# Row maxima and exponentials of two heads in one instruction each, in a cross-attention kernel

**Profiler page.** The page is one execution under the profiler, slowest core; times in us unless marked ns, Lnnn a source line. Parts: engine busy times, 40 slices in busy tenths (PEclk is TensorE's granted clock), DMA queues, the critical chain, the costliest instruction groups (busy, mean ns, idle before and its releaser), DMA issues.

```text
span 442.3 us, 5450 instructions
## 1 busy us (share of the span) xinstructions
PE 414.6 (94%) x1868; PEld 160.4 (36%) x1868; DVE 271.3 (61%) x477; ACT 220.2 (50%) x434; POOL 83.5 (19%) x95
## 2 busy tenths in 40 slices
PE   6978999999899699999999999999999988989997
PEld 2423453333234243333343433233444433333324
DVE  6444655666576356676675656667665576677256
ACT  3100114656466445656556555565555666556750
POOL 9200200011212010411220111321220204212320
PEclk9895567999999989999999999999999999999999
DMA  7587971029528953229516753358119160111111
GB/s 235 176 189 238 246 228 50 3 85 203 123 89 203 152 159 111 85 100 206 161 42 124 164 139 111 143 148 171 44 39 147 42 143 15 26 27 42 46 59 59
DMA packets 35611, 52.80 MB, mean 119 GB/s; under 512 B 10176, under 2 KB 21696, under 8 KB 34816
## 3 DMA queue, kind: packets, MB, share of 16 engines
q1 hardware_dynamic: 30024, 47.52, 42.6%
q10 hardware_dynamic: 2392, 2.42, 2.3%
q0 software_dynamic: 3168, 2.52, 2.0%
HBM read 31.22 MB, written 18.54 MB: 112 GB/s over the span
## 4 chain that ended last, share of the span: by engine, by line
PE 70%; DMA 17%; SPq 4%; DVE 4%; ACT 3%; issue 2%; ACTq 0%; DVEq 0%
PE st_bank L658 14%; PE pv_bank L685 14%; DMA denc<-og 10%; PE work L574 8%; PE mx_bank L672 7%; PE work L564 6%; PE work L619 5%; PE work L559 5%; DMA parts_scratch<-parts 3%; ACT P L834 2%; PE work L589 2%; DMA xT<-in_x_t_dram 2%; DVE mrow L938 2%; DMA kst<-parts_scratch 2%; PE work L569 2%
## 5 line engine op out<-in xcount | busy, mean ns | idle before, releaser
L938 DVE TENSOR_REDUCE mrow<-mx_bank 128x1 fp32r<-128x504 f32 x320 | 205.1, 675 | 117.3 <-PE mx_bank L672 117.0
L834 ACT ACTIVATE P<-st_bank 126x512 f32<-126x512 f32 x310 | 169.3, 596 | 137.9 <-PE st_bank L658 136.3
L672 PE MATMUL mx_bank<-kst,qst 48*128 48x504 f32 x320 | 125.9, 481 | 12.4 <-DVE mrow L938 7.1
L658 PE MATMUL st_bank<-qst,kst 49*126 49x512 f32 x310 | 117.3, 453 | 7.5 <-ACT P L834 6.7
L685 PE MATMUL pv_bank<-P,vaug 126*32 126x512 f32 x640 | 86.1, 610 | 0.0
L658 PEld LDWEIGHTS st_bank<-qst,kst 49*126 49x126 f32 x310 | 47.5, 185 | 92.8 <-issue 50.2
L672 PEld LDWEIGHTS mx_bank<-kst,qst 48*128 48x128 f32 x320 | 51.8, 194 | 28.9 <-DVE mrow L938 22.5
L574 PE MATMUL work<-wv,cT 128*126 128x320 f32 x128 | 53.2, 529 | 0.2
L1115 POOL DMA_DIRECT2D den_scratch<-denc x18 | 10.4, 578 | 141.5 <-DVE denc L957 141.5
L564 PE MATMUL work<-cT,wkd 128*128 128x512 f32 x64 | 33.6, 622 | 0.0
L574 PEld LDWEIGHTS work<-wv,cT 128*126 128x126 f32 x128 | 23.5, 213 | 22.6 <-issue 18.3
(11 more groups left out here) (96 smaller groups left out, 283.7 us busy)
## 6 DMA issues: line engine op xcount, KB each, us to landing
parts_scratch<-parts SPq DMA_DIRECT2D x15, 512.0 KB, 3.1
qst<-parts_scratch SPq DMA_DIRECT2D x16, 384.0 KB, 7.0
parts_scratch<-parts SPq DMA_DIRECT2D x23, 256.0 KB, 2.2
kst<-parts_scratch SPq DMA_DIRECT2D x14, 378.0 KB, 10.2
cT<-in_ctx_t_dram SPq DMA_DIRECT2D x4, 1024.0 KB, 7.5
xres<-in_x_dram SPq DMA_DIRECT2D x4, 640.0 KB, 4.7
out_dram<-ob SPq DMA_DIRECT2D x16, 160.0 KB, 1.8
den<-den_scratch POOLq DMA_DIRECT2D x18, 128.0 KB, 3.7
```

What stands on the lines that cost most here:

```text
L658: nc.tensor.matmul(bank[0:KT, :], kst[at:at + SR + 1, h // 2, kt * KT:(kt + 1) * KT].bitcast(f32r), qst[at:at + SR + 1, h // 2, :].bitcast ...
L672: nc.tensor.matmul(mx_bank[j % 2][:, 0:T], qst[at:at + SR, h // 2, n * QT:(n + 1) * QT].bitcast(f32r), kst[at:at + SR, h // 2, :].bitcast( ...
L834: nc.scalar.activation(P[:, s % 2, j, :], bank[0:KT, :], ACT.Exp, scale=SCALE).then_inc(exp_done, 1)
L938: nc.vector.tensor_reduce(mrow[:, group % 2, at:at + 1].bitcast(f32r), mx_bank[j % 2][:, 0:T], axis=AX.X, op=ALU.max).then_inc(mx_read, 1)
```

**Timings so far.**

| what | value |
|---|---|
| time, median of 3 (lowest to highest) | 441.3 us (439.9 to 446.38) |
| the profiled execution: time, span | 444.09 us, 442.3 us |
| busy share of the span: PE, DVE, ACT, POOL | 94%, 61%, 50%, 19% |
| PE busy, 165 to 265 us | 99.35 us, granted clock 1.00 |
| PE busy, 30 to 40 us | 4.87 us, granted clock 0.60 |
| PE busy, 40 to 60 us | 20.0 us, granted clock 0.50 |
| PE busy, 360 to 400 us (last batch) | 34.79 us, granted clock 1.00 |
| VectorE maximum of one head (128 x 504), mean | 675 ns |
| ScalarE exponential of one head (126 x 512), mean | 596 ns |

**Reference program.**

```python
q = split_heads(x @ w_q)            # (4, 20, 512, 16)
k, v = split_heads(text @ w_k), split_heads(text @ w_v)       # 504 keys
out_text = softmax(q @ k.T / sqrt(16)) @ v
out_ip = softmax(q @ k_ip.T / sqrt(16) + mask_ip) @ v_ip      # 8 keys
out = (merge(out_text) + merge(out_ip)) @ w_out + b_out + x
```

**Change tried.** One ScalarE instruction exponentiates two heads from two neighbouring PSUM banks, and one VectorE instruction takes the row maxima of two heads from two neighbouring banks; each waits for both matmuls, and its end frees both banks. Matmuls and their order stay, except that the maximum matmul of head h uses bank `h % 2`. The scratch holds the first part once instead of twice; the second copy in the stack is read by an extra DMA, so a fill is 8 DMAs per tile instead of 4. Of the 16 value pieces of the first batch 10 instead of 3 stand ahead of the first maxima, 6 instead of 13 between them.

```diff
-    FILLS = 2 * 2
+    FILLS = 2 * 2 * 2
-    AHEAD = [[("v", 0, 3)]]
-    WITH_MX = [[("v", 0, 1)], [("v", 1, 1)], [("v", 1, 1)], [("v", 1, 1)], [("v", 1, 1)], [("v", 2, 1)],
-               [("v", 2, 1)], [("v", 2, 1)], [("mt", 0, 1), ("v", 2, 1)], [("v", 3, 1)], [("v", 3, 1)], [("v", 3, 2)]]
+    AHEAD = [[("v", 0, 4), ("v", 1, 4), ("v", 2, 2)]]
+    WITH_MX = [[("v", 2, 1)], [("v", 2, 1)], [("v", 3, 1)], [("v", 3, 1)], [("v", 3, 1)], [("v", 3, 1)],
+               [], [], [("mt", 0, 1)], [], [], []]
-    STORES = [2] * (NP - 1) + [4]
+    STORES = [1] * (NP - 1) + [2]
...
-        st_bank = [pb(f"st_bank{i}") for i in range(2)]
-        mx_bank = [pb(f"mx_bank{i}") for i in range(2)]
+        st_pair = ctx.enter_context(nc.psum_tensor("st_pair", [128, 2, 512], fp32))
+        mx_pair = ctx.enter_context(nc.psum_tensor("mx_pair", [128, 2, 512], fp32))
+        st_bank = [st_pair[:, i, :] for i in range(2)]
+        mx_bank = [mx_pair[:, i, :] for i in range(2)]
...
-                yield scratch[again * rows:(again + 1) * rows], parts[r:r + rows, i, 0, :]
-                yield scratch[first * rows:(first + PARTS) * rows].rearrange("(i r) s -> r i s", i=PARTS), parts[r:r + rows, i]
+                yield scratch[0:PARTS * rows].rearrange("(i r) s -> r i s", i=PARTS), parts[r:r + rows, i]
...
-                source = scratch.rearrange("(r two h) s -> two r h s", two=2, h=rows // DH // 2)[odd]
-                yield stack[odd * HALF:odd * HALF + SR, pairs_of_heads, :], source[:, :, 0:width]
+                source = scratch[0:PARTS * rows].rearrange("(r two h) s -> two r h s", two=2, h=rows // DH // 2)[odd]
+                for slot, n in ((RUN[kind], PARTS), (AGAIN[kind], 1)):
+                    at = odd * HALF + slot * DH
+                    yield stack[at:at + n * DH, pairs_of_heads, :], source[0:n * DH, :, 0:width]
...
-                nc.tensor.matmul(mx_bank[j % 2][:, 0:T], qst[at:at + SR, h // 2, n * QT:(n + 1) * QT].bitcast(f32r),
+                nc.tensor.matmul(mx_bank[h % 2][:, 0:T], qst[at:at + SR, h // 2, n * QT:(n + 1) * QT].bitcast(f32r),
...
-                act.wait_ge(st_done, i + 1)
+                act.wait_ge(st_done, i + 2)
...
-                nc.scalar.activation(P[:, s % 2, j, :], bank[0:KT, :], ACT.Exp,
-                                     scale=SCALE).then_inc(exp_done, 1)
+                pair = mx_pair if wide and j == 2 else st_pair
+                nc.scalar.activation(P[:, s % 2, j:j + 2, :], pair[0:KT, :, :], ACT.Exp,
+                                     scale=SCALE).then_inc(exp_done, 2)
...
-                        exp(b, s, j, wide)
-                        if j == (3 if wide else 1) and s % NT == 0:
+                        if j % 2 == 0:
+                            exp(b, s, j, wide)
+                        if j == (2 if wide else 0) and s % NT == 0:
...
-                dve.wait_ge(mx_done, i + 1)
+                dve.wait_ge(mx_done, i + 2)
...
-                nc.vector.tensor_reduce(mrow[:, group % 2, at:at + 1].bitcast(f32r), mx_bank[j % 2][:, 0:T],
-                                        axis=AX.X, op=ALU.max).then_inc(mx_read, 1)
+                nc.vector.tensor_reduce(mrow[:, group % 2, at:GH * NT:2 * NT].bitcast(f32r), mx_pair[:, :, 0:T],
+                                        axis=AX.X, op=ALU.max).then_inc(mx_read, 2)
```

More of the change, by code:

```diff
@@ L272, in cross_attention_kernel @@
         mask = sb("mask", [128, B, NT, NIP])
-        parts_d = nc.dram_tensor("parts_scratch", [NP, len(PAIRS) * 128, S], fp32, kind="Internal").ap()
+        parts_d = nc.dram_tensor("parts_scratch", [NP, PARTS * 128, S], fp32, kind="Internal").ap()
         vip_d = nc.dram_tensor("vip_scratch", [B * NIP, D], fp32, kind="Internal").ap()
         den_d = nc.dram_tensor("den_scratch", [NG, GH, S], fp32, kind="Internal").ap()
-        st_bank = [pb(f"st_bank{i}") for i in range(2)]
-        mx_bank = [pb(f"mx_bank{i}") for i in range(2)]
+        st_pair = ctx.enter_context(nc.psum_tensor("st_pair", [128, 2, 512], fp32))
+        mx_pair = ctx.enter_context(nc.psum_tensor("mx_pair", [128, 2, 512], fp32))
+        st_bank = [st_pair[:, i, :] for i in range(2)]
+        mx_bank = [mx_pair[:, i, :] for i in range(2)]
         pv_bank = pb("pv_bank")
@@ L341, in scratch_of @@
                 return parts_d[2 * t + kind], rows
-            return parts_d[NP - 1, kind * len(PAIRS) * rows:(kind + 1) * len(PAIRS) * rows], rows
+            return parts_d[NP - 1, kind * PARTS * rows:(kind + 1) * PARTS * rows], rows
         def stores_of(i):
@@ L348, in stores_of @@
                 r = 0 if rows == 128 else kind * rows
-                first, again = RUN[kind], AGAIN[kind]
-                yield scratch[again * rows:(again + 1) * rows], parts[r:r + rows, i, 0, :]
-                yield scratch[first * rows:(first + PARTS) * rows].rearrange("(i r) s -> r i s", i=PARTS), parts[r:r + rows, i]
+                yield scratch[0:PARTS * rows].rearrange("(i r) s -> r i s", i=PARTS), parts[r:r + rows, i]
         def halves_of(kind, t):
@@ L832, in exp @@
                     act.wait_ge(pv_done, step - 1)
-                bank = wide_bank[j] if wide else st_bank[j % 2]
-                nc.scalar.activation(P[:, s % 2, j, :], bank[0:KT, :], ACT.Exp,
-                                     scale=SCALE).then_inc(exp_done, 1)
+                pair = mx_pair if wide and j == 2 else st_pair
+                nc.scalar.activation(P[:, s % 2, j:j + 2, :], pair[0:KT, :, :], ACT.Exp,
+                                     scale=SCALE).then_inc(exp_done, 2)
             def take_output(b, g):
@@ L934, in row_max @@
                     dve.wait_ge(work_done, done(*phase_of_mt(group - 2)))
-                dve.wait_ge(mx_done, i + 1)
-                head = j ^ 1
-                at = (head % 2 * 2 + head // 2) * NT + n
-                nc.vector.tensor_reduce(mrow[:, group % 2, at:at + 1].bitcast(f32r), mx_bank[j % 2][:, 0:T],
-                                        axis=AX.X, op=ALU.max).then_inc(mx_read, 1)
+                dve.wait_ge(mx_done, i + 2)
+                at = j // 2 * NT + n
+                nc.vector.tensor_reduce(mrow[:, group % 2, at:GH * NT:2 * NT].bitcast(f32r), mx_pair[:, :, 0:T],
+                                        axis=AX.X, op=ALU.max).then_inc(mx_read, 2)
             def lay_values(b, g):
@@ L986, in iteration @@
                         u = s + LEAD
-                        if u < STEPS:
+                        if j % 2 == 0 and u < STEPS:
                             row_max(b, u, j)
-                        elif has_next:
+                        elif j % 2 == 0 and has_next:
                             row_max(b + 1, u - STEPS, j)
@@ L1059, in _ @@
             for p in range(LEAD * SLOTS // 2):
-                for j in (p % 2 * 2, p % 2 * 2 + 1):
-                    row_max(0, p // 2, j)
+                row_max(0, p // 2, p % 2 * 2)
             for g in range(NG):
```

**Forecast.** TensorE was taken as the limit: batches lose 6, 8 and 10 us, 24 together; four-bank steps win about 1 back, the start 4; net +19, minus a little for absorbed waits, gives 458 us, range 446 to 469.

**Outcome.** Run time went up by 7.3%.

The changed kernel takes 472.31 us (median of 4 runs, 469.23 to 475.71) against 440.6 us before; the ratio is 1.073 with an interval of 1.0605 to 1.086. The profiled execution has a span of 473.9 us. Slower was forecast, but the time lies above the range of 446 to 469 us. Executions of one kernel differ by some us, the longer ones at a lower granted clock (475.71 us at 0.902, 469.37 us at 0.923), and both profiled ones, of 475.71 us here and of 444.09 us before, lie above their medians.

The account below looks back on a forecast made before the run.

Parts of the forecast that it names:

- What bounds the kernel: From 165 to 265 us TensorE is the limit, busy 99.35 us; fixed cost saved on VectorE and ScalarE buys nothing by itself.
- The round trip: Per half step: maxima 2.0 us, exponentials about 1.75; TensorE waits 0.3 us more with one key piece, 0.8 with none.
- The two middle batches: Waits for the paired banks lose about 4 us in each middle batch, so 8 us.
- The last batch: Nearly bare of pieces, it loses about 10 us by waits for the paired banks.
- The start: Gains 4 us: first part stored once (perhaps 1.5), value pieces in idle time, twelve maxima pairs 24 us against 26.5.
- The strongest way to the other side: Clock stays full through the start, ending 10 us earlier; late pieces hide most round trips: 431 us; faster by over 2%: 0.09.
- The first batch: Waits in second half steps: 9 x 0.3 + 4 x 0.8 = 6 us lost.

**Why the prediction was right in direction and too low in size.**

The main cause: one VectorE instruction that waits for two matmuls and frees both banks only at its end makes TensorE wait for a round trip of about 2.13 us in the half steps that have less work than that, 1.2 to 1.7 us. With the maxima alone in pairs the kernel took 468.93 us, with both pairings 472.31, with neither, the rest of the change kept, 435.87, and before the change 440.6. In the last batch those waits also let TensorE's clock fall to its lower level for nearly half of the time; filling them with an unneeded matmul made that batch 11.2 us shorter.

The stages named here are marked by ScalarE's copies of a group's output (five in a batch): the start ends with the first copy, and each batch with its own last one. A half step is the scores and maxima of two heads; a bare one has nothing behind them.

**What bounds the kernel: right.** The prediction said that TensorE is the limit and that cheaper instructions on VectorE and ScalarE buy nothing. After the change these two are busy 9.5 and 10.2 us less, and the kernel is 31.7 us slower by the medians. The joined maximum takes 1.21 us (put at 1.16) and two single ones took 1.27, so even on its own engine little was to be had. The Trainium skill ("Perfetto Trace Analysis", section "Optimizing Scalar/DVE Operations") says that grouping helps if the engine is saturated, and that breaking instructions up may help if it isn't and holds others up. This trace agrees, with VectorE 61% busy before.

**The round trip: right in mechanism, short by 0.1 us.** It was put at 2.0 us for the maxima, with waits of 0.3 us behind one piece and 0.8 us behind none. Measured were 2.13 us from maximum matmul to maximum matmul, a step of a middle batch that goes from 4.41 to 4.84 us, and a bare half step that goes from 1.24 to 2.14 us. That the maxima's trip is the longer of the two was right: with the exponentials alone in pairs the bare half step lasted 1.91 us (their trip was put at 1.75) and the kernel took 449.31 us. The two middle batches were to lose 8 us and lost 10.7, 6.0 and 4.7, each with a stretch at the lower clock.

**The last batch: this step failed.** It was put at about 10 us, by waits at full clock; a fall of the clock was put at nothing, without a reason. The batch lost 23.5 us, and its granted clock was 0.77 instead of 1.00. TensorE has no next batch to project there, so each bare half step ended in a wait of about 1.17 us; the clock fell about 5 us into the batch and went up and down until some 20 us before its end (1.00 from 440 to 460 us). At the lower level (1.2 GHz, granted clock 0.50) the value products of a step take 1.93 us where they take 1.07 at the upper one (2.4 GHz), and from the start of a half step to its value products pass 1.28 us (380.06 to 381.34) where 0.88 did (375.23 to 376.11). This is the timeline of TensorE in the changed kernel, one step at either level:

```profile
375.23 0.49 PE L661 MATMUL st_pair<-qst,kst 49*126 49x512 f32 x1 [1.17 <-ACT P L838]
...
376.11 1.07 PE L688 MATMUL pv_bank<-P,vaug 126*32 126x512 f32 x8
377.34 0.78 PE L661 MATMUL st_pair<-qst,kst 49*126 49x512 f32 x1 [0.17 <-ACT P L838]
...
380.06 0.76 PE L661 MATMUL st_pair<-qst,kst 49*126 49x512 f32 x1 [1.26 <-ACT P L838]
...
381.34 1.93 PE L688 MATMUL pv_bank<-P,vaug 126*32 126x512 f32 x8
```

With an unneeded matmul in those gaps the batch took 86.45 us at clock 0.94, although its steps kept the round trip. So about half of the 23.5 us, at least 11.2, was the clock, and at most 12.3, by subtraction, the waits, near the 10 that were forecast: the term that was missing is the clock. The Trainium skill ("TensorE: Matmul & The Clock Gate", section "A second HAM failure mode: psum-queue depth-cycling") tells of a kernel whose short idle times between groups of matmuls make the clock swing between half and full. This trace agrees, with 0.77 on average over 97.62 us. The same waits in the middle batches, behind pieces and so shorter, left the clock at 0.97 and 0.98.

**The start: near the forecast at the first scores, by luck, and mostly lost behind them.** It was put at 4 us: 1.5 from the smaller store and 2.5 because twelve pairs of maxima at 2.0 us each take 24 us and not 26.5. The first scores did come 3.6 us earlier (58.0 instead of 61.6 us), but by other terms. The maxima began 3.2 us earlier, at 31.9 instead of 35.1 us: the chain that ended last goes there through TensorE's value pieces and no longer through the store and the read-back (7.58 and 6.76 us); what the smaller store and the moved pieces gave each was not run. The twelve pairs took 26.1 us, only 0.4 less, as each took 2.19 us once the clock had fallen at 36 us. Then 2.7 us were lost up to the first output copy. Of these, 2.0 lie in a piece of 24 small matmuls behind the first scores, which now took 4.61 us at granted clock 0.50 and before had taken 2.57 us at 0.99; with both pairings undone it took 4.61 us too, so this part is not the pairing.

So the start as a whole gained 0.9 us. With both pairings undone and the rest of the change kept, the twelve pairs took 19.4 us at granted clock 0.81 (0.58 in the changed kernel), and the first output copy came at 76.15 us instead of 83.96. So the other edits did pay; the pairing spent their gain. The strongest way to the other side, a full clock through the start, didn't come true.

**The first batch: 6 us of loss were forecast, and it got 2.0 us shorter.** Against the run with both pairings undone the stage did lose, but only 2.0 us; why so little stays open. But the kernel before had stood still for 3.9 us at 150.8 us, TensorE behind VectorE and VectorE behind a DMA of denominators (`denc`). In the changed kernel that wait of VectorE went from 4.9 to 1.5 us, a gain that the prediction didn't count. That was luck for the forecast: with the 6 us of loss it would have missed by 8 us more. The kernel before, the view of the waits from 140 to 160 us (us in total, times, longest us):

```profile
DVE denc L957 <- DMA denc<-og: 4.9, 1, 4.9
...
PE mx_bank L672 <- DVE mrow L938: 3.9, 1, 3.9
```

The same view after:

```profile
DVE denc L961 <- DMA denc<-og: 1.5, 1, 1.5
```

That the smaller store is what shortened this DMA wait is argued from its place in the same queue and was not run by itself; what was run is that the store, the fills and the early pieces together, without pairs, bring the first batch from 80.70 to 76.65 us and this wait to 2.6 us.

**What to carry to other kernels.**

Merging two instructions that each free a buffer turns a ping-pong into a single buffer: count the whole round trip, from the first matmul of the pair to the release of both banks, against the work that the producer has in between. Where the producer is the limit, a merge on a consumer that isn't buys nothing and can cost the trip in every round. Price such waits where the producer has least other work, and ask there what its idle time does to TensorE's clock, since here the lower level made the last batch's loss nearly double.

**What the runs showed of the hardware that was not expected.**

- Many waits of 1.17 us, with matmuls between them, were enough for TensorE's granted clock to fall in the last batch (0.77 on average); a matmul of 1.12 us in eleven of the gaps, whose result nobody uses, brought it to 0.94 and the kernel's time down by 9 us (472.31 to 463.26, medians).
- One instruction over two banks costs nearly what two back to back do: 1.21 against 1.27 us on VectorE, 1.02 against 1.08 us on ScalarE.
- The engine that the waits name is not always the one that sets the time: TensorE waited 21.8 us for the exponentials in pairs and 9.0 for the maxima, yet unpairing the exponentials moved the time by less than the intervals tell (472.31 to 468.93 us), and unpairing the maxima brought it to 449.31.
